# A recurrence over eight heads: two interleaved halves of four heads, or all eight in one instruction

### Which function is being tuned?

```python
def rec_step(carry, inp):
    R, h = carry
    zt, kt, vt, bt = inp
    q_rec = softmax(h)                              # over the 32 values of a head
    v_old = einsum('bhij,bhj->bhi', R, kt)
    R = R + (bt * (vt - v_old))[..., :, None] * kt[..., None, :]
    h = zt + einsum('bhij,bhj->bhi', R, q_rec)
    return ((R, h), h)
_, hs = scan(rec_step, (R0, h0), (z, rk, rv, rbeta))   # 8 steps, H = 8 heads of DH = 32
```

### What was edited?

Each operation of the recurrence covers all eight heads at once. The two PSUM banks are no longer one for each half; step `i` sums into bank `i % 2`, 256 columns of it. A sum of `zprod` waits until ScalarE has copied the step before last. The three pairs of semaphores become three single ones, and the exponentials are counted one a step. The fillers are drawn once after each operation of the recurrence, as they were after each pair.

```diff
-            for name in ("rec0", "rec1") if stage == "rec" else (stage,):
-                wait(eng, v_did[name], tiles * STEPS[name])
+            wait(eng, v_did[stage], tiles * STEPS[stage])
...
-            def rec(t, half):
+            def rec(t):
...
-                    a.did(V.tensor_tensor(zprod[:, hh, 0:m, :],
-                                          dots[:, hh, 0:m, ROWS + i].unsqueeze(3).broadcast_to([P, HH, m, DH]),
-                                          u[:, hh, 0:m, :], ALU.mult))
+                    wait(dve, z_summed, t * ROWS + i)
+                    a.did(V.tensor_tensor(zprod[:, :, 0:m, :],
+                                          dots[:, :, 0:m, ROWS + i].unsqueeze(3).broadcast_to([P, H, m, DH]),
+                                          u[:, :, 0:m, :], ALU.mult))
...
-                        dve.wait_ge(h_summed[half], t * ROWS + (i + 1))
+                        h_sum = h_ps[i % 2][:, 0:HD].rearrange("p (h d) -> p h d", h=H)
+                        dve.wait_ge(h_summed, t * ROWS + (i + 1))
                         a.did(V.tensor_reduce(hmax_, h_sum, AX, ALU.max))
                         yield
                         a.settle()
-                        a.did(V.tensor_tensor(eh_, h_sum, hmax_.unsqueeze(2).broadcast_to([P, HH, DH]), ALU.subtract))
+                        a.did(V.tensor_tensor(eh_, h_sum, hmax_.unsqueeze(2).broadcast_to([P, H, DH]), ALU.subtract))
...
-                halves = rec(t, 0), rec(t, 1)
-
                 after = iter(front(t + 2) if ahead else ())
-                for k, _ in enumerate(halves[0]):
-                    next(halves[1], None)
+                for k, _ in enumerate(rec(t)):
                     for _ in range(ELU_AT.get(k, 0)):
                         next(keys, None)
                     next(after, None)
-                run(halves[1])
...
-                def summed(half, src, m, last):
-                    for j in range(m):
-                        mm = T_.matmul(h_ps[half][:, 0:HH * DH], ident[:], src[:, half * HH:(half + 1) * HH, j, :],
-                                       start=(j == 0 and not last), stop=(j == m - 1 and last), skip_group_check=True)
+                def summed(i, src, last):
+                    for j in range(i + 1):
+                        mm = T_.matmul(h_ps[i % 2][:, 0:HD], ident[:], src[:, :, j, :],
+                                       start=(j == 0 and not last), stop=(j == i and last), skip_group_check=True)
                     return mm
 
                 for i in range(ROWS):
-                    for half in range(2):
-
-                        pe.wait_ge(v_did[f"rec{half}"], t * STEPS[f"rec{half}"] + REC_Z(i))
-                        wait(pe, hs_copied[half], t * ROWS + i)
-                        summed(half, zprod, i + 1, False).then_inc(z_summed[half], 1)
-                    for half in range(2):
-                        pe.wait_ge(v_did[f"rec{half}"], t * STEPS[f"rec{half}"] + REC_P2(i))
-                        summed(half, prod, i + 1, True).then_inc(h_summed[half], 1)
+
+                    pe.wait_ge(v_did["rec"], t * STEPS["rec"] + REC_Z(i))
+                    wait(pe, hs_copied, t * ROWS + (i - 1))
+                    summed(i, zprod, False).then_inc(z_summed, 1)
+                    pe.wait_ge(v_did["rec"], t * STEPS["rec"] + REC_P2(i))
+                    summed(i, prod, True).then_inc(h_summed, 1)
...
                 for i in range(ROWS):
-                    for half in range(2):
-                        if i < ROWS - 1:
-
-                            act.wait_ge(v_did[f"rec{half}"], t * STEPS[f"rec{half}"] + REC_EXP(i))
-                            part = eh[:, half * HH:(half + 1) * HH]
-                            S.activation(part, part, ACT.Exp).then_inc(h_exp, 1)
-                        else:
-                            act.wait_ge(h_summed[half], t * ROWS + ROWS)
-                        S.copy(hs[:, i, half * HH:(half + 1) * HH],
-                               h_ps[half][:, 0:HH * DH].rearrange("p (h d) -> p h d", h=HH)).then_inc(hs_copied[half], 1)
+                    if i < ROWS - 1:
+
+                        act.wait_ge(v_did["rec"], t * STEPS["rec"] + REC_EXP(i))
+                        S.activation(eh[:], eh[:], ACT.Exp).then_inc(h_exp, 1)
+                    else:
+                        act.wait_ge(h_summed, t * ROWS + ROWS)
+                    S.copy(hs[:, i], h_ps[i % 2][:, 0:HD].rearrange("p (h d) -> p h d", h=H)).then_inc(hs_copied, 1)
```

More of the change, by code:

```diff
@@ L24 @@
 H, DH = 8, 32
-HH = H // 2
-H_EXPS = 2 * (ROWS - 1)
+H_EXPS = ROWS - 1
 HD = H * DH
@@ L101 @@
 STEPS = dict(setup=20 + RSQRT + ROWS + 8, encode=9 + RSQRT, front=NORM + 6 + RSQRT, mix=6, dots=2, elu=5, rkprep=2, rksum=4, rdots=15,
-             back=NORM + 2, gates=19, init=2, delta=14, rdelta=13, rec0=74, rec1=74, tail=NORM + 5)
+             back=NORM + 2, gates=19, init=2, delta=14, rdelta=13, rec=74, tail=NORM + 5)
 def is_first(t):
@@ L349, in build @@
         y_back = sem("y_back")
-        z_summed = [sem(f"z_summed{i}") for i in range(2)]
-        h_summed = [sem(f"h_summed{i}") for i in range(2)]
-        hs_copied = [sem(f"hs_copied{i}") for i in range(2)]
+        z_summed = sem("z_summed")
+        h_summed = sem("h_summed")
+        hs_copied = sem("hs_copied")
         ones_set = sem("ones_set")
@@ L770, in delta @@
                 a = stage("delta", t)
-                for half in range(2):
-                    wait(dve, h_summed[half], t * ROWS)
+                wait(dve, h_summed, t * ROWS)
                 for l in range(ROWS - 1, 0, -1):
@@ L804, in r_delta @@
                 a.close()
-            def rec(t, half):
[L809 to L813, removed]
+            def rec(t):
+                a = stage("rec", t)
+                p_, qd_, eh_, hmax_, w_ = prod, qd, eh[:], hmax[:], wprod
                 def z_products(i):
                     m = i + 1
-                    wait(dve, z_summed[half], t * ROWS + i)
-                    a.did(V.tensor_tensor(zprod[:, hh, 0:m, :],
-                                          dots[:, hh, 0:m, ROWS + i].unsqueeze(3).broadcast_to([P, HH, m, DH]),
-                                          u[:, hh, 0:m, :], ALU.mult))
+                    wait(dve, z_summed, t * ROWS + i)
+                    a.did(V.tensor_tensor(zprod[:, :, 0:m, :],
+                                          dots[:, :, 0:m, ROWS + i].unsqueeze(3).broadcast_to([P, H, m, DH]),
+                                          u[:, :, 0:m, :], ALU.mult))
                     assert a.n == REC_Z(i)
@@ L828, in rec @@
                     if i == 0:
-                        a.did(V.tensor_reduce(qd_[:, :, 1:2], rk[:, hh, 1:2, :], AX, ALU.add))
+                        a.did(V.tensor_reduce(qd_[:, :, 1:2], rk[:, :, 1:2, :], AX, ALU.add))
                         yield
@@ L836, in rec @@
                     else:
-                        dve.wait_ge(h_exp, t * H_EXPS + (2 * (i - 1) + half + 1))
-                        a.did(V.tensor_tensor(p_[:, :, 0:m + 1, :], rk[:, hh, 0:m + 1, :],
-                                              eh_.unsqueeze(2).broadcast_to([P, HH, m + 1, DH]), ALU.mult))
+                        dve.wait_ge(h_exp, t * H_EXPS + ((i - 1) + 1))
+                        a.did(V.tensor_tensor(p_[:, :, 0:m + 1, :], rk[:, :, 0:m + 1, :],
+                                              eh_.unsqueeze(2).broadcast_to([P, H, m + 1, DH]), ALU.mult))
                         yield
@@ L845, in rec @@
                         a.settle()
-                        a.did(V.tensor_tensor(w_[:, :, 0:m, 0:m], rdots[:, hh, 0:m, 0:m],
-                                              qd_[:, :, 1:m + 1].unsqueeze(2).broadcast_to([P, HH, m, m]), ALU.mult))
-                        a.did(V.reciprocal(qr_, qd_[:, :, 0]))
+                        a.did(V.tensor_tensor(w_[:, :, 0:m, 0:m], rdots[:, :, 0:m, 0:m],
+                                              qd_[:, :, 1:m + 1].unsqueeze(2).broadcast_to([P, H, m, m]), ALU.mult))
+                        a.did(V.reciprocal(qr[:], qd_[:, :, 0]))
                         yield
@@ L854, in rec @@
                         a.did(V.tensor_tensor(qd_[:, :, 1:m + 1], qd_[:, :, 1:m + 1],
-                                              qr_.unsqueeze(2).broadcast_to([P, HH, m]), ALU.mult))
+                                              qr[:].unsqueeze(2).broadcast_to([P, H, m]), ALU.mult))
                         yield
                         a.settle()
-                    a.did(V.tensor_tensor(p_[:, :, 0:m, :], ru[:, hh, 0:m, :],
-                                          qd_[:, :, 1:m + 1].unsqueeze(3).broadcast_to([P, HH, m, DH]), ALU.mult))
+                    a.did(V.tensor_tensor(p_[:, :, 0:m, :], ru[:, :, 0:m, :],
+                                          qd_[:, :, 1:m + 1].unsqueeze(3).broadcast_to([P, H, m, DH]), ALU.mult))
                     assert a.n == REC_P2(i)
@@ L1176, in h_turned @@
                 for i in range(ROWS // 2):
```

(3 more changed lines are left out.)

### What does the profiler show before the change?

How to read it: one execution, slowest core, us unless ns; L and a number is a source line. 1 busy time by engine, 2 the same in 40 slices (tenths; PEclk the granted TensorE clock), 3 DMA queues, 4 the chain that set the end, 5 groups by cost and what they waited for, 6 DMA issues and landing times.

```text
span 2969.9 us, 42662 instructions
## 1 busy us (share of the span) xinstructions
PE 2050.5 (69%) x13746; PEld 1296.6 (44%) x13746; DVE 2309.5 (78%) x5152; ACT 901.0 (30%) x1920; POOL 381.3 (13%) x261
## 2 busy tenths in 40 slices
PE   1875467767686867768676776768576867767565
PEld 1453353526263453626354352626344453626251
DVE  0472989797887879787887979788887879797881
ACT  0334233232332323232332333233332323233212
POOL 0000003030201203020110303020110203030202
PEclk9885688878685878768686887868797888879787
DMA  2000002020201102020110102020111102020202
GB/s 69 0 0 15 4 14 58 13 58 19 58 19 30 34 14 60 18 58 19 37 28 25 50 17 58 19 58 19 37 29 29 47 16 60 17 58 19 61 1 65
DMA packets 101067, 97.36 MB, mean 33 GB/s; under 512 B 38878, under 2 KB 67839, under 8 KB 100609
## 3 DMA queue, kind: packets, MB, share of 16 engines
q1 hardware_dynamic: 100834, 94.33, 12.2%
HBM read 80.64 MB, written 13.63 MB: 32 GB/s over the span
## 4 chain that ended last, share of the span: by engine, by line
DVE 38%; PE 36%; issue 12%; ACT 10%; SPq 3%; DMA 1%; DVEq 0%; ACTq 0%; POOL 0%; POOLq 0%
PE h_ps L1223 17%; DVE hs L755 5%; DVE rdots L759 4%; PE ring_ps L1096 4%; DVE prod L839 2%; ACT hT L1474 2%; DVE hs L795 2%; PE vec_ps L1195 2%; DVE qd L843 2%; PE l_pair L1159 2%; SPq L383 2%; DVE zprod L819 2%; DVE prod L858 2%; PE ring_ps L1128 1%; ACT exT L1431 1%
## 5 line engine op out<-in xcount | busy, mean ns | idle before, releaser
L487 POOL TENSOR_TENSOR gx<-xT,gb 128x512 f32<-128x512 f32 x256 | 380.5, 1489 | 2568.9 <-DMA gb<-g_rows 1952.7
L1223 PE MATMUL h_ps<-zprod,ident 128*128 128x128 f32 x2304 | 382.2, 336 | 26.6 <-DVE zprod L819 26.4
L1223 PEld LDWEIGHTS h_ps<-zprod,ident 128*128 128x128 f32 x2304 | 356.5, 245 | 86.0 <-issue 48.8
L1223 PE MATMUL h_ps<-prod,ident 128*128 128x128 f32 x2304 | 322.8, 301 | 101.0 <-DVE prod L858 100.9
L1261 PE MATMUL l_pair<-gx,w 64*128 64x512 f32 x1024 | 324.3, 709 | 95.8 <-POOL gx L487 59.2
L1223 PEld LDWEIGHTS h_ps<-prod,ident 128*128 128x128 f32 x2304 | 306.6, 215 | 112.7 <-DVE prod L858 112.6
L1474 ACT ACTIVATE hT<-l_pair 128x1024 f32<-128x1024 f32 x256 | 263.0, 1027 | 299.1 <-PE l_pair L1261 298.6
L1096 PE MATMUL ring_ps<-slowT,oT 64*128 64x256 f32 (+1 forms) x768 | 208.6, 497 | 162.8 <-ACT exT L1433 113.5
L1275 PE MATMUL y_ps<-hT,w 128*64 128x512 f32 x1024 | 288.3, 643 | 0.1
L819 DVE TENSOR_TENSOR zprod<-dots,u 128x128 f32<-128x128 f32 (+7 forms) x256 | 203.8, 817 | 103.2 <-PE h_ps L1223 100.5
L1512 ACT ACTIVATE eh<-eh 128x128 f32<-128x128 f32 x224 | 69.5, 310 | 677.4 <-DVE eh L870 677.4
(11 more groups left out here) (194 smaller groups left out, 2972.6 us busy)
## 6 DMA issues: line engine op xcount, KB each, us to landing
gb<-g_rows SPq DMA_DIRECT2D x256, 256.0 KB, 3.9
gram_rows<-exT SPq DMA_DIRECT2D x512, 16.0 KB, 1.8
raw<-gram_rows SPq DMA_DIRECT2D x128, 64.0 KB, 2.3
out_h<-h_all SPq DMA_DIRECT2D x16, 256.0 KB, 3.7
kqT<-in_dft SPq DMA_DIRECT2D x1, 1536.0 KB
w<-in_L_ffn_w SPq DMA_DIRECT2D x3, 512.0 KB
g_rows<-gT SPq DMA_DIRECT2D x16, 64.0 KB, 1.5
prod<-in_phase SPq DMA_DIRECT2D x1, 873.0 KB
```

Source lines behind the costliest of these rows:

```text
L487: pool.tensor_tensor(gx[e % 2][:], xT[:], gb[slot][:, e % CHUNK, :], ALU.mult).then_inc(gx_ready, 1)
L1223: mm = T_.matmul(h_ps[half][:, 0:HH * DH], ident[:], src[:, half * HH:(half + 1) * HH, j, :], start=(j == 0 and not last), stop=(j == m - ...
```

### What were the times without the change?

| | |
|---|---|
| median of 3 runs (2964.48 to 2983.96) | 2964.9 us |
| the profiled execution, own time | 2971.65 us |
| its span | 2969.9 us |
| PE busy (TensorE matmuls) | 2050.5 us, 69% |
| PEld busy (TensorE weight loads) | 1296.6 us, 44% |
| DVE busy (VectorE) | 2309.5 us, 78% |
| ACT busy (ScalarE) | 901.0 us, 30% |
| POOL busy (GpSimd) | 381.3 us, 13% |
| mean granted TensorE clock, share of full speed | 0.789 |
| chain that ended last | DVE 38%, PE 36%, issue 12%, ACT 10% |

### What did the forecast say?

The prediction took TensorE to pace most steps of the recurrence, six of eight. Its terms, +1.9, +1.5, -1.2 and -0.5, summed to +1.7 us a tile, by 16 tiles 27 us, giving 2992 us, range 2945 to 3030.

### Faster or slower?

Run time went up by 0.66%.

The changed kernel took 2996.6 us (median of 8 runs, 2989.5 to 3001.8) beside 2976.7 us for the kernel before on the same chip (8 runs, 2964.5 to 2996.3): ratio 1.0066, 95% interval 1.0034 to 1.0098. Run again later with nothing edited, it took 2994.0 us (10 runs) beside 2985.9 us (13 runs): ratio 1.0012, interval 0.9992 to 1.0033. So the medians put it 0.1 to 0.7% above, about 8 to 20 us; the interval of the first comparison lies clear of 1, that of the second takes it in.

What follows compares the result with a forecast made beforehand.

Steps and rivals of the forecast that it cites:

- The last step is a plain chain, +1.5 us a tile: Last step: sums start after the whole product, not its first half, and after the later exponential; +1.5 us a tile.
- The relu starts 0.3 us later in six steps, +1.9: Chain from hmax to relu: dependent 256-element instructions take about 0.9 us, not 0.53, delaying the relu; +1.9 us a tile.
- 256 columns save at most 10 ns a pair, -1.2: TensorE's sums: one 256-column instruction replaces two of 128, saving at most some 10 ns a pair; -1.2 us a tile.
- The rival that this should save 40 ns a pair: TensorE's halved weight loads and issues give back 5 us a tile over 128 pairs, 2925 us; faster by over 1%: 0.17.
- VectorE's fixed costs in the early steps, -0.5: Early steps, where VectorE paces: fewer instructions save their fixed costs; -0.5 us a tile.
- halved instructions bring VectorE nearly nothing, since neighbours overlap: VectorE's products: two of 1024 already overlap in 2.36 us, so one of 2048 gains perhaps 0.1 us, mostly eaten by dependence.
- the sum itself: Whole forecast: the recurrence's terms sum to +1.7 us a tile, by 16 tiles 27 us.
- TensorE keeps its columns: TensorE's sums in the recurrence: the same columns remain, 24 instructions of 128 taking 2.84 us, 0.12 each.

### Why was the prediction right or wrong?

The forecast was 2992 us, 27 us more, from +1.7 us a tile. Measured were 2996.6 us, and +8 to +20 us in the two comparisons. The median moved as forecast (in the second comparison within the noise) and the time is in the range, but partly by luck: a term that was too small and one that was missing have opposite signs, and the kernel before took 11.8 us more beside the changed one than the 2964.9 us that the forecast was added to. Most weight, 0.45, was on slower by over 1%; it came out within 1%.

**Main cause.** The changed kernel is slower because TensorE can no longer start to sum the first four heads' product while VectorE makes the other four, and, behind the longer wait, does part of the sums at its lower clock; most of that loss was given back by something that the prediction didn't have, a stall at the loop's jump that went away. The 16 recurrences together took 58 us more, 46 of them in the last step. With that one product in two instructions again in every step, each half summed as soon as it is ready, and all else as changed, the kernel took 2934.3 us beside 2994.0 for the changed one, and the recurrences 1406.5 us, not 1455.7. In the kernel before, the stall cost 34 us: the stretches between recurrences took 1146.9 us, and 1113.1 without it. With the changed kernel's sums alone made narrow again, so that TensorE's loop was nearly as long as before, the stall was back in each of twelve turns, these stretches took 1172.9 us and the kernel 3040.9 us (that kernel leaves part of `h` out, so only its times can be read).

**"The last step is a plain chain, +1.5 us a tile": right in kind, half in size.** It measured +2.9. That the sums start later was seen rightly, and this alone came to 1.9: TensorE's wait ahead of them went from 3.08 to 5.02 us. Taken as unchanged was the length of the sums, and they went from 5.47 to 6.65 us, with the granted clock over them at 0.54, not 0.72. With only the last step's product in halves, wait and sums were 3.95 and 5.44 us, the clock 0.72 again, and the kernel took 2964.0 us.

**"The relu starts 0.3 us later in six steps, +1.9": right in two of the six, and its price was too high.** Counted from the end of the sums, the relu came 0.25 us later in steps 4 and 5, 0.13 in step 3, and no later in steps 0 to 2. TensorE's pauses between the sums of one step and the next grew from 572.8 to 586.0 us over all tiles, 0.8 a tile. Most even of that isn't the relu's: with the product in halves in every step and all else as changed, the relu was as late, the pauses took 577.8 us, and steps 3 to 6 of all tiles 838.6 us, as before the change. So in that kernel the later relu cost, net of all that stayed fused with it, no more than 5 us, 0.3 a tile. No run moved the relu alone: with the exponentials in halves it stayed where it was.

**"256 columns save at most 10 ns a pair, -1.2": the size was right for full clock and came to nothing.** The 32 narrow sums of step 7's `zprod` took 3.84 us, the 16 wide ones 3.72, 8 ns for each pair. Over the first seven steps of all tiles the sums took 555.5 us after and 556.4 before, and 563.0 in a second profile of the changed kernel, so no saving is seen there. A tile has 144 such pairs, not the 128 of the forecast. The rival that this should save 40 ns a pair fell with it.

**"VectorE's fixed costs in the early steps, -0.5": right in size, but not by that cause.** Steps 0 to 2 took 9.1 us less in all, 0.6 a tile. With the last step's product alone in halves, and steps 0 to 2 as in the changed kernel, they took 331.6 us, 2.8 more than before the change. In the 13 tiles between the first and the last two, TensorE's wait ahead of step 0's sums of `prod` was 1.39 us before, 0.41 as changed and 1.34 with those halves. So the gain hangs on the slow step 7, not on VectorE's instructions in the early steps; by what way stays open. That halved instructions bring VectorE nearly nothing, since neighbours overlap, held: its busy time fell by 48 us and the span grew.

**The step that failed** is the sum itself: it took "TensorE keeps its columns" for all that TensorE's program does, left out the stall's 34 us and had the last step at half its size. Only the recurrence was summed; the loop as a whole wasn't looked at. The profile before had both signs, a pause of 3.1 to 3.8 us put down to issue ahead of the transposes of `hs`, twelve times, and 2.24 MB on an instruction queue.

**Unequal tiles.** A cost per tile times 16 hid that the loss is uneven. In the last tile, where no values and grams of a next tile fill TensorE's pauses, the recurrence went from 72.2 to 84.3 us. The first and the last two tiles have 26.5 of the 58 us, the other 13 have 2.4 us each.

### What carries over to other kernels?

Two instructions on half the heads are not overhead when another engine has long work to do on their result: keep halves where that engine can start on the first (here sums of 5 us behind a product of 2.3 us, 60 us in all). Where the work behind is short, try it: halves of hmax and the exponential brought next to nothing. Ahead of the forecast, look at the loop's jump on each engine. A pause put down to issue there, together with traffic on an instruction queue in every turn, says that a shorter loop body may be worth more than any operation in it. And where TensorE works at its lower clock behind some of its waits, price a longer wait together with the sums behind it.

### What did the runs show of the hardware that was not expected?

- TensorE's loop with 1773 or 1785 records a turn (matmuls, weight loads and its sequencer's) fetched its instructions anew in every turn, 137 packets of 16 KiB in all, and stood still 3.0 to 3.8 us at each jump; with 1641 or fewer it fetched nothing in the loop (24 to 26 packets in all). Where between the two the edge lies wasn't tried.
- The same stall cost next to nothing in five turns and about 5 us in seven, and in those seven the granted clock from 15 to 35 us behind the last sums was 0.50, not 0.69 to 0.71. The runs of the kernel before lay between 2964 and 3005 us, those of the changed one between 2985 and 3002, and those with the product in halves in every step between 2932 and 2937. That the stall makes the times uneven isn't shown: with wide sums of `zprod` alone there is no stall, and four runs lay between 2937 and 2958.
- Less work can be slower work: 16 wide matmuls took 6.65 us behind 5.02 us of idle time, the same columns as 32 narrow ones 5.44 us behind 3.95, with a granted clock of 0.54 and 0.72 over them.
